# Moving the neighbour tile's gated product to GpSimd and its sum behind the second norms, in an eight-core local-attention block

### What does this kernel compute?

```python
def ffn(x, gate_w, w1, w2, w3):
    scores = softmax(x @ gate_w)                     # 8 experts
    top_scores, top_idx = top_k(scores, 2)
    scale = zeros(T, E).at[arange(T)[:, None], top_idx].set(top_scores)
    xs = scale.T[:, :, None] * x[None, :, :]
    h = silu(einsum('etd,edh->eth', xs, w1)) * einsum('etd,edh->eth', xs, w3)
    return einsum('eth,ehd->etd', h, w2).sum(axis=0)

def attn(x, in_proj_w, in_proj_b, out_w, out_b):     # 16 heads of 8
    q, k, v = split(x @ in_proj_w.T + in_proj_b)
    scores = q k^T / sqrt(8), -inf where |i - j| > 64
    return (softmax(scores) @ v) @ out_w.T + out_b

x = x + 0.5 * ffn(layernorm(x), gate_w, w1, w2, w3)  # x: 2048 x 128 f32
x = x + attn(layernorm(x), in_proj_w, in_proj_b, out_w, out_b)
x = x + 0.5 * ffn(layernorm(x), gate_w, w1, w2, w3)
```

### Which lines change?

HALO's `gated` leaves VectorE. ScalarE copies HALO's first up product from PSUM to a new SBUF tile, `up_halo`, ahead of the first `hidden_transposed`; GpSimd multiplies that copy with the scales (`gated_kept`) ahead of the second norm's first `rstd`. On VectorE HALO's `added` now stands behind `normalised` of OUTER, where it stood ahead of it.

```diff
+    m.up_halo = sb("up_halo", [P, EH])
+    m.up_halo_kept = sem("up_halo_kept")
...
 def gpsimd_program(...)
+    def gated_kept(f, t):
+        pool.wait_ge(m.up_halo_kept, 1)
+        pool.wait_ge(f.s_sc, t + 1)
+        nc.gpsimd.tensor_tensor(f.u[:, t, :].rearrange("p (e f) -> p e f", e=E), m.up_halo[:].rearrange("p (e f) -> p e f", e=E),
+                                f.sc[:, t, :].unsqueeze(2).broadcast_to([P, E, FH]), ALU.mult).then_inc(f.s_u, 1)
...
     scaled_twice(f1, OUTER)
     marked(n1, f1, HALO)
+    gated_kept(f1, HALO)
     rstd(n2, INNER)
     scaled_twice(f1, HALO)
     rstd(n2, OUTER)
...
 def vector_program(...)
     scales(f1, HALO, HALO)
     second_stats(INNER)
-    gated(f1, HALO)
     normalised(n2, m.x1, INNER)
     second_stats(OUTER)
+    normalised(n2, m.x1, OUTER)
     added(f1, HALO)
-    normalised(n2, m.x1, OUTER)
...
 def scalar_program(...)
     exponentials(n1, f1, HALO)
+    act.wait_ge(f1.s_a, HALO + 1)
+    nc.scalar.activation(m.up_halo[:], f1.a[HALO], ACT.Copy).then_inc(m.up_halo_kept, 1)
     hidden_transposed(f1, INNER)
     hidden_transposed(f1, OUTER)
     tanh(f1, HALO)
```

### What did one profiled run look like?

One profiled execution on the slowest core, in us unless ns is written; L12 is line 12 of the kernel. 1 busy time (PEld: TensorE's weight loads), 2 busy tenths in 40 slices (PEclk: granted clock), 3 DMA queues, 4 the chain that ended last, 5 costly groups with the idle time before them and its releaser, 6 DMA issues.

```text
span 64.6 us, 1680 instructions; the slowest of 8 cores (61.5 to 64.6 us)
## 1 busy us (share of the span) xinstructions
PE 53.4 (83%) x627; PEld 32.3 (50%) x627; DVE 42.4 (66%) x185; ACT 29.7 (46%) x84; POOL 13.3 (21%) x26
## 2 busy tenths in 40 slices
PE   4997659998999675999897999879299499999750
PEld 1344233543975144876574665555265264546440
DVE  0075715499778718979980989838835689989510
ACT  0073500363225445995994769939240232154400
POOL 5212300698039425005200000000210002000000
PEclk9999985599999999999999999999999999999999
DMA  0749830000000000000000000000000000000011
GB/s 0 139 77 271 251 131 12 0 0 0 0 5 0 0 0 10 0 5 0 0 10 0 0 0 10 0 0 10 0 0 0 0 10 5 0 0 0 0 41 41
DMA packets 1880, 1.66 MB, mean 26 GB/s; under 512 B 336, under 2 KB 1616, under 8 KB 1872
## 3 DMA queue, kind: packets, MB, share of 16 engines
q1 hardware_dynamic: 1152, 0.95, 6.1%
q10 hardware_dynamic: 720, 0.60, 3.3%
HBM read 1.42 MB, written 0.13 MB: 24 GB/s over the span
## 4 chain that ended last, share of the span: by engine, by line
PE 50%; DVE 25%; DMA 11%; issue 5%; ACT 2%; POOL 2%; SPq 1%; DVEq 0%
DMA w<-in_w 11%; PE psum L916 9%; PE psum L805 7%; PE psum L902 6%; PE psum L825 5%; PE psum L810 4%; PE psum L938 4%; PE psum L945 4%; DVE a_sc L605 3%; PE psum L819 3%; PE psum L960 2%; DVE n_bnst L402 2%; DVE f_u L468 2%; DVE f_v L473 2%; DVE x L496 2%
## 5 line engine op out<-in xcount | busy, mean ns | idle before, releaser
L754 ACT ACTIVATE a_pr<-a_sc,a_mx 128x192 f32<-128x192 f32 x32 | 12.7, 447 | 3.8 <-DVE a_mx L605 3.8
L605 DVE CUSTOM_DVE_ANT_0 a_sc<-psum,bands 128x192 f32<-128x192 f32 x32 | 9.5, 353 | 4.7 <-PE psum L902 4.6
L831 PE MATMUL psum<-const-bfloat16-1.0 128*128 128x512 bf16 x33 | 10.7, 447 | 0.8 <-PEq L1097 0.8
L339 POOL TENSOR_TENSOR n_rstd<-n_ve,mhalf 128x1 f32<-128x1 f32 x6 | 3.8, 641 | 31.6 <-DVE n_ve L410 31.5
L805 PE MATMUL psum<-w,f_xnT 128*128 128x512 f32 (+1 forms) x12 | 6.8, 671 | 1.3 <-DMA w<-in_w 1.3
L916 PE MATMUL psum<-ident,a_pr 128*128 128x128 f32 x48 | 7.0, 280 | 0.1
L902 PE MATMUL psum<-k,qm 32*64 32x192 f32 x128 | 4.7, 346 | 1.7 <-DVE a_mx L605 1.0
L707 ACT ACTIVATE f_th<-f_u 128x512 f32<-128x512 f32 x5 | 3.2, 631 | 6.3 <-DVE f_u L468 6.3
L916 PEld LDWEIGHTS psum<-ident,a_pr 128*128 128x128 f32 x48 | 5.1, 140 | 1.8 <-issue 1.1
L468 DVE TENSOR_TENSOR f_u<-psum,f_sc 128x512 f32<-128x512 f32 x5 | 3.5, 692 | 3.5 <-PE psum L805 3.0
L712 ACT ACTIVATE f_hT<-psum 128x256 f32<-128x256 f32 x10 | 3.4, 383 | 5.1 <-PE psum L819 5.0
(11 more groups left out here) (76 smaller groups left out, 79.1 us busy)
## 6 DMA issues: line engine op xcount, KB each, us to landing
w<-in_w ACTq DMA_DIRECT2D x1, 259.5 KB, 7.6
w<-in_w ACTq DMA_DIRECT2D x2, 128.0 KB, 4.5
w<-in_w SPq DMA_DIRECT2D x2, 128.0 KB, 7.1
w<-in_w SPq DMA_DIRECT2D x1, 256.0 KB, 8.1
x<-in_x SPq DMA_DIRECT2D x1, 128.0 KB, 2.4
out<-x SPq DMA_DIRECT2D x2, 64.0 KB, 1.6
bands<-in_bands SPq DMA_DIRECT2D x1, 96.0 KB, 7.9
x<-in_x SPq DMA_DIRECT2D x1, 64.0 KB, 4.0
```

The source lines that it names most:

```text
L339: nc.gpsimd.tensor_tensor(n.rstd[:, t, :], n.ve[:, t, :], m.mhalf[:, 0:1], ALU.pow).then_inc(n.s_rstd, 1)
L605: nc.vector.tensor_tensor_reduce(out=a.sc[:, pair, at], in0=a.score[i][:, 0:KEYS], in1=m.bands[:, head // H, :], scale=-HD ** -0.5, scalar ...
L754: nc.scalar.activation(a.pr[:, pair, e * KEYS:(e + 1) * KEYS], a.sc[:, pair, e * KEYS:(e + 1) * KEYS], ACT.Exp, bias=a.mx[:, head:head + 1 ...
L831: nc.tensor.matmul(m.idle_ps[bank][:, 0:columns], nc.const_aps.tensor(1.0, [P, P], BF16), nc.const_aps.tensor(1.0, [P, columns], BF16), st ...
```

### What were the times without the change?

| | |
|---|---|
| Time, median of 3 runs | 65.2 us (65.06 to 65.22) |
| Profiled execution: span of the slowest core (core 7) | 64.6 us |
| Spans of the 8 cores | 61.5 to 64.6 us |
| PE busy | 53.4 us (83%) |
| DVE (VectorE) busy | 42.4 us (66%) |
| ACT (ScalarE) busy | 29.7 us (46%) |
| POOL (GpSimd) busy | 13.3 us (21%) |
| Chain that ended last, by engine | PE 50%, DVE 25%, DMA 11%, issue 5%, ACT 2%, POOL 2% |

### What happened to the run time?

The kernel now needs 1.5% more time.

The first measurement says slower: 65.94 and 66.46 us in two of four executions, against 65.06 to 65.22 us before; ratio 1.015, 95% interval 1.011 to 1.019. The median of the four is 66.91 us. The same kernel, executed 13 more times beside the kernel before (17 times), took 65.31 us in the median against 65.32 us: ratio 1.000, interval 0.995 to 1.004. Both measurements stand; the experiments ask why they differ.

The account below looks back on a forecast made before the run. The chain of waits was taken to run through the own tiles' two second norms and TensorE's fixed order; 0.36 us of removed wait less 0.25 us for the copy gave 0.11 us gained, so 65.1 us, range 64.8 to 65.4.

Parts of the forecast that it names:

- a sum of 0.11 us gained: At the first scores: 0.25 us later against 0.36 us of removed wait, 0.11 us gained and carried to the end.
- The copy ahead of INNER's transposed hidden tile: ScalarE's copy pushes that tile's start from 15.54 to 15.79, and TensorE, packed, carries the 0.25 us to the transpose.
- The wait removed in front of OUTER's transpose: OUTER's normed tile ready some 0.52 us earlier; TensorE lacks it for only 0.36 us, so at most 0.36 us.
- INNER's norm was taken as free: INNER's rstd, 0.57 us, meets no VectorE sum; GpSimd has room for the product, about 1.1 us, before it.
- VectorE slowing GpSimd: Strongest opposing case: norm still late, by this or GpSimd's new product, copy's delay not bought back, 65.45 us; slower 0.20.
- taking the gated product off VectorE gives almost nothing more: On VectorE: removing gated adds almost nothing to the gain, as OUTER's residual waits for its down product.

### Why the prediction missed

The prediction was 65.1 us with a range of 64.8 to 65.4 us, from a sum of 0.11 us gained; the first measurement came out at 65.94 and 66.46 us in its two quicker executions, slower by 1.5%.

**The main cause of the measured 1.5% is the late and slow start of single cores, ahead of the change, and not the change.** Executed 13 more times, the unaltered kernel took 65.31 us against 65.32 us before. The metric is the slowest of eight cores, and in both of the quicker first executions the slowest core had a mean granted clock of 0.973 or 0.974. In the one of 65.94 us, whose trace was kept, core 7 took 64.2 us and core 0, whose mean clock reads 1.000, 63.3 us. VectorE's hidden tile of INNER (the first own tile), the last mark before the change acts, came at 14.36 us on core 7 and at 13.41 us on core 0: 0.95 us of difference, against 0.9 us at the end. From there to the first scores of attention both took 9.05 us. What delayed core 7 is in part weights that came late and in part the clock: TensorE had stood idle for 1.29 us waiting for weights, and its first four up products started 0.36 us later than on core 0 and lasted 3.42 us against 2.69 us there, and 1.88 us on the quickest core. Over 8 to 12 us core 7's granted clock averages 0.57, that is, mostly at the lower of its levels of 1.2 and 2.4 GHz. For the execution of 66.46 us only the core's span (64.7 us) and clock (0.974) are on record. The Trainium skill, in "TensorE: Matmul & The Clock Gate", section "Part 1: The HAM clock gate", says that the point where the clock rises varies from run to run of one kernel. The traces are in line with it: three products of constants ahead of the up products take 1.49 us from 6.86 us on core 0 in this execution, and 0.81 us from 6.38 us on core 0 in a later one of the same kernel, though the granted clock is recorded as 1.00 in both.

Why all four of the first executions drew such a core stays open. Chance alone is a weak account: of the 13 repeated executions 4 took 65.94 us or more, and of the 48 later ones of the kernel before 12 did, so four of four would come once in about a hundred times or less. With ScalarE's copy alone added to the kernel before, four of four took 66.37 us or more; but with the whole change on a semaphore that was there, or that with a wait on GpSimd, none of 21 reached 65.94 us, so nothing here points at the changed instructions.

**The step that failed outright: the spread was left out of the range.** The prediction took the slowest core as given and gave the range to the uncertainty of its own terms alone. The kernel before alone ranges from 64.99 to 67.55 us in 31 executions, and from 65.06 to 68.62 us in 17. Its three times of 65.06 to 65.22 us looked like a spread of 0.2%, but the eight spans of 61.5 to 64.6 us beside them showed how much a single core can lose. A range as narrow as 0.6 us held the median of 13 executions (65.31 us) and not that of the first four.

**The net came out right by luck, and its terms did not.** Call the stretch the time from INNER's hidden tile on VectorE to the first scores; it holds all that was changed. The forecast was 0.11 us gained there, and 0.09 us was measured, 9.14 to 9.05 us on all cores but those whose third up product (that of HALO, the neighbour tile) is very late. Three terms missed and nearly cancel:

- *The copy ahead of INNER's transposed hidden tile was to cost 0.25 us.* It costs nothing on most cores: with the copy alone the transposed tile starts 0.96 us after VectorE's hidden tile, as before, because ScalarE waits there for TensorE's transposes and the copy fits in. It costs 0.25 us, as computed, on a core where HALO's up product ended late (the transposed tile starts 1.21 us after the hidden tile instead of 0.96 us, stretch 9.39 us). On such a core the change loses rather than gains, as on one core of the repeated executions with a stretch of 9.43 us, where the copy costs 0.38 us. The price had been read on core 7 of one execution, where HALO's up product ended 0.66 us after the start of the hidden tile, against 0.13 to 0.37 us on its other seven cores: its span of 64.6 us was a bad draw, while an ordinary execution's slowest core has 63.3 to 63.8 us.
- *The wait removed in front of OUTER's transpose was to give at most 0.36 us.* It gives 0.54 us: with the sum moved behind the norm and nothing else, OUTER's rstd (the norm's factor, which GpSimd computes) fell from 1.09 to 0.55 us and the stretch from 9.14 to 8.60 us. The 0.36 us of idle time in the profile counts from the modelled end of the matmul before, and the transpose can start 0.16 us ahead of that.
- *INNER's norm was taken as free.* This is the wait that the sum lacks. The prediction looked at VectorE slowing GpSimd and not at the reverse. With the gated product ready early, GpSimd's second product of HALO starts right behind INNER's rstd, at 18.64 us, and VectorE's normed tile, issued at 18.71 us, takes 1.06 us instead of 0.34 us. Letting GpSimd's product wait for that tile brought it back to 0.35 us and the stretch to 8.57 us. So this collision costs 0.48 us, and it eats nearly all of the gain from moving the sum.

Sum on most cores: 0.54 us gained by the moved sum, 0.03 us by the rest of the change once the collision is out of the way (8.60 to 8.57 us), 0.48 us lost to the collision, nothing for the copy: 0.09 us gained. The 0.03 us was not tested by itself; that taking the gated product off VectorE gives almost nothing more was forecast, and it fits.

That GpSimd's product holds VectorE's tile is shown by making it wait; through which ports, no run here shows. The Trainium skill names the collision: "SBUF — State Buffer", in "SBUF: two separate sides", states that VectorE, in an instruction with two SBUF inputs (beside a GpSimd instruction that reads SBUF) or in a two-port mode, and GpSimd take one shared pair of ports as a whole, and whichever starts first keeps it to its end. This case's traces agree in two places: GpSimd first by 0.07 us, and VectorE's tile takes 1.06 us; VectorE's sum first at 20.55 us before the change, and GpSimd's rstd from 20.56 us takes 1.09 us. A third place bears it out by half: before the change VectorE's normed tile is first, at 19.21 us, and takes its usual 0.34 us, but GpSimd's product, begun at 19.38 us and so inside it, takes 1.07 us against 1.04 us elsewhere, which shows little of a hold. A second page of the Trainium skill, "VectorE: DVE Perf Modes", in "The perf-mode tier table (the rule you actually need)", lists a float32 `tensor_scalar` between SBUF tiles at twice the rate. By that the normed tile, which has only one SBUF tensor, would be among the instructions that take both ports; no run here shows its mode.

### What carries over to other kernels?

Moving work to GpSimd moves the start of everything behind it there: list what each GpSimd instruction will now run beside on VectorE, and which of the two starts first, for single-input float32 instructions too. Here one wait on a semaphore, behind the short instruction on the critical path, was worth 0.48 us; moving the sum alone gave as much as the whole change with that wait, to 0.03 us (stretches of 8.60 and 8.57 us), and needs no copy that late cores pay for. And before a difference of 1% on eight cores is explained, compare a stretch between two marks around the change on the same core; where it doesn't hold the difference, execute the kernel more often and look at the cores' clocks.

### What did the runs show of the hardware that I had not expected?

- Time minus the slowest core's span is nearly constant, 1.66 to 1.80 us over all kernels here, so a time and a span can be checked for coming from the same execution.
- The mean granted clock does not show all of the loss. Core 1 of the repeated kernel reads 1.00 and has a span of 65.3 us, the longest of its execution; its first four up products took 3.78 us, twice the 1.88 us of the quickest core. The durations of like matmuls show it. The ordinary slowest core has it too: the cores with spans of 62.8 to 64.0 us at a clock of 1.00 took 2.58 to 2.90 us for these four, and those below 62.6 us took 1.88 to 1.98 us.
- The distance between two instructions repeats to 0.01 us over cores and executions, where nothing delays one of them: the stretch was 9.14 us on all eight cores of the profiled execution before, and 9.05 or 9.06 us on all eight after, on the quickest core and on the slowest. A stretch measures 0.1 us where the times of the whole kernel don't, even 13 of them.
